# Packed host inputs, a routing split into groups of 4, 4, 3, 3, 1 and 1 tiles, a combine stage in PSUM, and no unread products in steps 0 to 4

### What does this kernel compute?

```python
x = LN(x + attention_16_heads(x))                        # 8 channels a head, qkv and output with bias
x = LN(x + softmax(x @ ctx.T * C**-0.5 + mask * -1e9) @ ctx)
x = LN(x + fp8_rounded(x / s_in) * s_in @ (w * s_w).T + bias)
q, k, v = (gelu(x @ W1 + b1) @ W2 + b2 for three W1, W2)
x = LN(x + LN(tril(q @ k.T / sqrt(128 * 256)) @ v) * ln_w + ln_b)
q = x @ Wq + bq; k = ctx @ Wk + bk; v = ctx @ Wv + bv
x = LN(x + softmax(q @ k.T * C**-0.5) @ v)
logits = x @ wg.T + bg                                    # 8 experts
weights = softmax(the two largest logits, the rest at -inf)
for e in range(8):                                        # hidden size 512
    g = x @ Wgate[e].T; u = x @ Wup[e].T
    out += (g * sigmoid(g) * u) @ Wdown[e].T * weights[:, e]
x = LN(x + out)
```

### What does the change do?

The host now hands over one array of the first constants and weights and one of the rest (rows and biases spread over all partitions), x both by rows and turned, the mask in 128 rows of 375, and the context rows padded to 128 partitions. So 33 small loads become two, PE no longer turns x, and the order of the first loads is another. The last two tiles are routed alone, one by one, and groups 3 and 4 are routed inside steps 19 and 20. Tiles 11 to 14 are scattered before the last group is routed. In the combine stage PE adds three products a tile in PSUM (identity times the token rows, and a diagonal of weights times each of the two expert rows), VectorE takes the statistics from PSUM and ScalarE normalises; there are five loads and ten stores, over groups of 2, 3, 4, 4 and 3 tiles. GpSimd makes the diagonals ahead of the expert stage. The ones in steps 0 to 4 are left out; those near the end are kept in other numbers.

```diff
...
+BACK = ((0, 2), (2, 3), (5, 4), (9, 4), (13, 3))
...
+
+GROUPS = ((0, 4), (4, 4), (8, 3), (11, 3), (14, 1), (15, 1))
+ROUTED_FROM = (9, 13, 16)
+
+
+def group_of(t):
+    return max(g for g, (first, _) in enumerate(GROUPS) if t >= first)
+
+
 def scattered_in(s):
 
-    if s < 3 * QT:
+    if s < 12 or s > 20:
         return range(0)
-    if s < STEPS - 2:
-        return range(s - 3 * QT, s - 3 * QT + 1)
-    ahead = STEPS - 2 - 3 * QT
-    return range(ahead + 2 * (s - STEPS + 2), ahead + 2 * (s - STEPS + 3)) if s < STEPS else range(ahead + 4, T)
+    return range(s - 12, s - 11) if s < 19 else (range(7, 10), range(10, 14))[s - 19]
 
...
-    g, piece = divmod(s - LAST_LAG - QT + 1, QT)
-    return (g, piece) if 0 <= g < T // QT and piece < 3 else None
-
...
-            def load_ctx(i):
-
+            def load_xT(i):
+                after(sp, pa_kv, i - U)
+                nc.sync.dma_start(xT[:, i % U, :], a["x_T"][:, i, :]).then_inc(xT_ld[i % U], 16)
+
+            def load_x(n, first, end):
+                nc.sync.dma_start(X[:, first:end, :], a["x_rows"][:, first:end, :]).then_inc(x_ld[n], 16)
+
+            def load_turned(i):
+                after(sp, p1_s, i - U, 3, 3)
+                nc.sync.dma_start(turn[i % U], a["ctx_T"][i]).then_inc(turn_ld[i % U], 16)
+
+            def load_rows(i):
                 after(sp, p1_pv, i - U)
-                nc.sync.dma_start(turn[i % U], a["ctx_T"][2 * i:2 * i + 2, :, :].rearrange("b d s -> d b s")
-                                  ).then_inc(turn_ld[i % U], 16)
-                src = a["ctx_1024"][2 * i:2 * i + 2, :, :].rearrange("b (p c) d -> p b (c d)", c=SC)
-                for p in (slice(0, WIDE), slice(WIDE, SP)):
-                    nc.sync.dma_start(nat[i % U][p].rearrange("p (b c) d -> p b (c d)", b=2), src[p]
-                                      ).then_inc(nat_ld[i % U], 16)
+                nc.sync.dma_start(nat[i % U], a["ctx_rows"][i]).then_inc(nat_ld[i % U], 16)
 
...
-            nc.sync.dma_start(qkv_w[:], a["L0_attn_qkv_w"]).then_inc(w_a, 16)
-            nc.sync.dma_start(proj_w[:], a["L0_attn_proj_w"]).then_inc(w_a, 16)
-            for v, n in ((a["L0_attn_qkv_b"][0:C], BQ), (a["L0_attn_qkv_b"][C:2 * C], BK)):
-                src, dst = col(v, n)
-                nc.sync.dma_start(dst, src).then_inc(w_a, 16)
-            for v, n in ((a["L0_attn_qkv_b"][2 * C:3 * C], R_BV), (a["L0_attn_proj_b"], R_PB)):
-                nc.sync.dma_start(rows[:, n, :], v.partition_broadcast(128)).then_inc(w_a, 16)
-            nc.sync.dma_start(mask_in, a["mask_Bx1xS2_fk0"].rearrange("b o s -> b (o s)")).then_inc(mk_in, 16)
-            sp.wait_ge(pads, 1)
+            nc.sync.dma_start(first_in[:], a["first"]).then_inc(w_a, 16)
+            nc.sync.dma_start(mask_in, a["mask"]).then_inc(mk_in, 16)
             for i in range(U):
-                load_x(i)
-            load_weights()
+                load_xT(i)
+            load_x(0, 0, U)
+            load_turned(0)
             sp.wait_ge(mk_sc, 1)
-            nc.sync.dma_start(mask_dram, mask_sc.rearrange("b c p -> b (c p)")).then_inc(mk_out, 16)
-            load_ctx(0)
+            nc.sync.dma_start(mask_dram.rearrange("b s -> (b s)").rearrange("(p n) -> p n", p=128), mask_sc).then_inc(mk_out, 16)
+            nc.sync.dma_start(rest_in[:], a["rest"]).then_inc(w_c, 16)
             sp.wait_ge(mk_out, 16)
             load_mask(0)
+            load_rows(0)
+            load_turned(1)
             load_mask(1)
-            load_ctx(1)
+            load_x(1, U, T)
+            load_rows(1)
+            sp.wait_ge(cleared, 1)
...
-            def step_g(r, u):
-                i = U * r + u
-                wait(sp, ES["c2"], i - U + 1)
-                nc.sync.dma_start(back[:, u, :, :].rearrange("p k c -> p (k c)"),
-                                  expert_out[NBLK * BLK:, :].rearrange("(p t k) c -> p t (k c)", t=T, k=TOP)[:, bass.ds(i, 1), :]
-                                  .rearrange("p i c -> p (i c)")).then_inc(gathered[u], 16)
-            pipeline(sp, step_g, 0)
+            for g, (first, n) in enumerate(BACK):
+                nc.sync.dma_start(back[:, first:first + n].rearrange("p t k c -> p (t k c)"),
+                                  expert_out[NBLK * BLK:, :].rearrange("(p t k) c -> p (t k c)", t=T, k=TOP)[:, TOP * C * first:TOP * C * (first + n)]
+                                  ).then_inc(gathered[g], 16)
+            for first, n in BACK:
+                sp.wait_ge(ES["x"], first + n)
+                for b in range(2):
+                    nc.sync.dma_start(out.rearrange("(t b) n c -> b n t c", b=2)[b][:, first:first + n, :],
+                                      X[HALF * b:HALF * b + N, first:first + n, :]).then_inc(out_st, 16)
+            sp.wait_ge(out_st, 16 * 2 * len(BACK))
 
...
-                scatter(t)
-
+            scatter(14)
+            scatter(15)
+
+
+
+            pool.wait_ge(ES["w"], 3)
+            for d, k, first, n in ((0, 0, 0, T), (1, 1, 0, SC), (2, 1, SC, T - SC)):
+                nc.gpsimd.tensor_tensor(diagonals[d], ident.unsqueeze(1).to_broadcast([128, n, 128]),
+                                        weight[:, k, first:first + n].unsqueeze(2).to_broadcast([128, n, 128]), ALU.mult).then_inc(ES["dg"], 1)
...
+            def roots(g):
+                now = slice(BACK[g][0], sum(BACK[g]))
+                pool.wait_ge(ln_mv, sum(BACK[g]))
+                nc.gpsimd.tensor_scalar(last_vare[:, now].unsqueeze(2), last_mv[:, now, 1:2], EPS, None, ALU.add).then_inc(ln_ve, 1)
+                pool.wait_ge(ln_ve, g + 1)
+                nc.gpsimd.tensor_tensor(last_rstd[:, now], last_vare[:, now], minus_half[:].to_broadcast([128, BACK[g][1]]), ALU.pow).then_inc(ln_rs, 1)
+            for g in range(len(BACK)):
+                roots(g)
 
...
+            def route_turn(g, bank):
+
+                first, n = GROUPS[g]
+                after(pe, ln[L_X1], first + n - 1, 4, 4)
+                for k in range(n):
+                    m = nc.tensor.transpose(ps[:, bank, 128 * k:128 * (k + 1)], tile(X, first + k), ident)
+                m.then_inc(RS["xt"], 1)
+
+            def route_logits(g, bank):
...
+                    (route_turn, route_logits, route_prefix)[piece](g, 2)
+                elif s == STEPS - 3:
+                    after(pe, sb_xT, T - 1)
+                    route_turn(3, 5)
+                    route_logits(3, 5)
 
...
+                    pe.wait_ge(RS["dv"], RN * 4 + 15)
+                    route_turn(4, 5)
                 if live(i4):
                     after(pe, sc_q2, i4)
...
                     after(pe, s0_PT, i3, 1, 3)
                     turn_scores(0, 3, 2)
-                if live(i0):
-                    pe.wait_ge(x_ld[i0 % U], 32 * (i0 // U + 1))
-                    after(pe, sb_xT, i2)
-                    nc.tensor.transpose(ps[:, 5, 0:128], xin[:, i0 % U, :], ident).then_inc(pa_xt, 1)
-                if s in (1, 2):
-                    keep_busy(14 - 4 * s, 7)
                 if live(i1):
...
                     turn_heads(3, 1)
-                if s == 0:
-                    keep_busy(6, 7)
                 if live(i0):
-                    after(pe, sa_xT, i0)
-                    nc.tensor.matmul(ps[:, 5, 128:256], qkv_w[:, 0:C], W["a_xT"], start=True, stop=True).then_inc(pa_q, 1)
+                    pe.wait_ge(xT_ld[i0 % U], 16 * (i0 // U + 1))
+                    after(pe, sb_xT, i2)
+                    nc.tensor.matmul(by_batch(ps[:, 5, 128:256]), qkv_w[:, 0:C], tokens(i0), start=True, stop=True).then_inc(pa_q, 1)
                 if live(i3):
                     after(pe, s0_PT, i3, 3, 3)
...
                     turn_scores(1, 4, 2)
-                if s in (1, 2):
-                    keep_busy(5, 7)
-                elif s in (3, 4):
-                    after(pe, v0_m2, i3, 1, 2)
-                    keep_busy(5 if s == 3 else 2, 2)
...
                     mix(1, i5, 0)
-                if s < 3:
-                    keep_busy((5, 2, 6)[s], 7)
-                elif s in (3, 4):
-                    after(pe, ln[L_X0], i3, 1, 4)
-                    after(pe, sd_qT, i4)
-                    keep_busy(4, 7)
...
                     nc.tensor.transpose(ps[:, 7, 128:256], W["e_on"], ident).then_inc(pe_ot, 1)
-            for s in (STEPS, STEPS + 1):
-                route(s)
-            keep_busy(40, 3)
+            keep_busy(7, 3)
+            pe.wait_ge(RS["dv"], RN * 5 + 15)
+            route_turn(5, 5)
+            keep_busy(2, 3)
+            route_logits(5, 5)
+            keep_busy(10, 3)
+            route_prefix(5, 5)
+            keep_busy(24, 3)
...
 
+            def own_rows(i):
+                nc.tensor.matmul(ps[:, i % 8, 0:C], ident, tile(X, i), start=True, stop=False)
+
+            pe.wait_ge(ES["dg"], 3)
+            pe.wait_ge(ES["y"], NBLK)
+            for i in range(7):
+                own_rows(i)
+            keep_busy(12, 7)
+            own_rows(7)
```

(127 more changed lines are left out.)

325 lines of the change are left out of this document (134 added, 191 removed).

### Where does the old version spend its time?

The page is one execution under the profiler, slowest core; times in us unless marked ns, Lnnn a source line. Parts: engine busy times, 40 slices in busy tenths (PEclk is TensorE's granted clock), DMA queues, the critical chain, the costliest instruction groups (busy, mean ns, idle before and its releaser), DMA issues.

```text
span 651.0 us, 14438 instructions
## 1 busy us (share of the span) xinstructions
PE 563.6 (87%) x5119; PEld 424.5 (65%) x5120; DVE 368.1 (57%) x1107; ACT 312.4 (48%) x646; POOL 210.6 (32%) x439
## 2 busy tenths in 40 slices
PE   7769789999999999999999999998789799999700
PEld 6646646667566566675766666566668799999600
DVE  3435266675665768766758765545336144544385
ACT  1322645656547556565484565564220366666300
POOL 2111223133133231333343334334325244444432
PEclk9988799999999999999999999998899899999955
DMA  3799930729569697275383572553200111111041
GB/s 93 217 263 273 239 87 5 234 54 312 176 194 263 185 277 223 53 207 165 82 243 93 158 206 59 181 202 94 117 16 31 50 46 45 49 49 44 24 132 54
DMA packets 33991, 89.38 MB, mean 137 GB/s; under 512 B 6144, under 2 KB 19200, under 8 KB 33680
## 3 DMA queue, kind: packets, MB, share of 16 engines
q1 hardware_dynamic: 29776, 83.31, 45.0%
q0 software_dynamic: 2144, 4.41, 2.1%
q10 hardware_dynamic: 2016, 0.92, 0.5%
HBM read 74.91 MB, written 13.70 MB: 136 GB/s over the span
## 4 chain that ended last, share of the span: by engine, by line
PE 65%; DVE 11%; ACT 6%; issue 6%; DMA 4%; POOL 3%; SPq 3%; POOLq 0%; DVEq 0%
PE ps L537 13%; PE ps L522 10%; PE ps L782 10%; PE ps L530 7%; PE ps L789 5%; DMA mbc<-mask_scaled 2%; PE ps L546 2%; PE ps L668 2%; PE ps L757 2%; PE ps L742 2%; ACT PT L810 1%; PE ps L601 1%; DVE P L1113 1%; ACT c_qk L820 1%; DVE small L1060 1%
## 5 line engine op out<-in xcount | busy, mean ns | idle before, releaser
L537 PE MATMUL ps<-big,PT 125*64 125x128 f32 x1536 | 101.5, 285 | 3.7 <-ACT w_d_qT L806 3.0
L421 POOL TENSOR_SCALAR vare<-mv 128x1 f32<-128x1 f32 x96 | 20.9, 218 | 255.7 <-DVE mv L947 255.7
L537 PEld LDWEIGHTS ps<-big,PT 125*64 125x64 f32 x1536 | 87.9, 142 | 18.6 <-issue 15.6
L810 ACT ACTIVATE PT<-ps 125x512 f32<-125x512 f32 x80 | 46.1, 596 | 54.6 <-PE ps L530 54.6
L782 PE MATMUL ps<-big 128*128 128x128 f32 x560 | 69.6, 278 | 0.0
L782 PEld LDWEIGHTS ps<-big 128*128 128x128 f32 x560 | 66.6, 195 | 0.0
L530 PE MATMUL ps<-kc,P 128*125 128x128 f32 x384 | 61.5, 298 | 5.3 <-ACT P L846 1.8
L530 PEld LDWEIGHTS ps<-kc,P 128*125 128x125 f32 x384 | 49.4, 196 | 12.7 <-ACT PT L810 7.6
L423 POOL TENSOR_TENSOR rstd<-vare,minus_half 128x1 f32<-128x1 f32 x96 | 54.0, 562 | 8.0
L913 ACT ACTIVATE big<-big 128x512 f32 x70 | 40.1, 622 | 32.8 <-PE ps L782 31.5
L522 PE MATMUL ps<-big,w_b_xT 128*64 128x500 f32 x192 | 50.6, 607 | 0.0
(11 more groups left out here) (192 smaller groups left out, 1010.7 us busy)
## 6 DMA issues: line engine op xcount, KB each, us to landing
big<-in_ctx_T SPq DMA_DIRECT2D x16, 1500.0 KB, 9.5
big<-in_ctx SPq DMA_DIRECT2D x16, 1344.0 KB
mbc<-mask_scaled SPq DMA_DIRECT2D x32, 375.0 KB, 5.4
routed<-zeros SPq DMA_DIRECT2D x4, 1935.0 KB, 19.4
big<-in_moe_T SPq DMA_DIRECT2D x2, 3072.0 KB, 10.6
big<-in_ctx SPq DMA_DIRECT2D x16, 156.0 KB
big<-routed SPq DMA_DIRECT2D x35, 64.5 KB, 1.8
big<-expert_out SPq DMA_DIRECT2D x16, 128.0 KB, 2.2
```

The costliest lines, as they stand in the source:

```text
L537: m = nc.tensor.matmul(ps[HALF * b:HALF * (b + 1), 7, 0:128], PT[n][0:SP, c, HALF * b:HALF * (b + 1)], nat[i % U][0:SP, SC * b + c, :], st ...
L810: nc.scalar.activation(PT[n][0:SP, 4 * third:4 * third + 4, :].rearrange("p c t -> p (c t)"), ps[0:SP, bank, :], ACT.Identity).then_inc(s_ ...
```

### How fast was the old version?

| What | Number |
|---|---|
| Time, median of 3 | 655.63 us |
| Profiled execution, its own time | 652.87 us |
| Span of its trace | 651.0 us |
| PE busy, over the span | 563.6 us (87%) |
| VectorE, ScalarE, GpSimd busy | 368.1, 312.4, 210.6 us |
| First product of step 0 that uses the weights (L650) starts | 10.37 us |
| First row maximum with the mask (L1113, step 2) starts | 40.21 us |
| The same in step 3 | 62.43 us |
| Last normalised tile ahead of routing (L963) | 490.58 us |
| Last scatter to the experts' table is issued | 508.73 us |
| First gate products of an expert block (L782) | 514.55 us |
| First gather of the combine stage starts to move | 618.41 us |
| Mean granted PE clock, 40 to 70 us and 70 to 100 us | 0.83, 0.89 |

### Faster or slower?

The kernel now needs 2.6% less time.

The changed kernel took 637.89 us, the median of 4 runs (636.36 to 641.81), against 655.76 us before in the same comparison (4 runs); the ratio over all runs is 0.974, with a 95% interval of 0.969 to 0.979 (the two medians alone give 0.973). It is 17.87 us faster, and 0.89 us above the forecast range. The profiled execution took 637.29 us, with a span of 635.1 us. The profiled execution before (652.87 us) lies 2.9 us under its median and this one 0.6 us under its own, so the two spans differ by 15.9 us and not by 17.87 us.

What follows compares the result with a forecast made beforehand. Four stretches, each with its own limit (products' path at the start, PE in the full pipeline, table of blocks in the last routing): 7 - 2 + 4 + 6 + 14 = 29 us off 655.63, so 626.5 us; range 616 to 637.

Steps and rivals of the forecast that it cites:

- The start: Start up to step 2's row maximum: packed loads and no turning of x save 7 us, less 2 us without ones.
- The full pipeline: Full pipeline, where PE sets the pace: one turning less a tile, about 0.3 us, gives 4 us over the run.
- The drain: Steps 19 and 20: VectorE's routing chain there costs 3 us, taken off the last routing's 9 us.
- The tail: Last routing, after the last normalised tile: shorter group chain and two scatters instead of eight save 9 us.
- The combine stage: First gather to end: gathers about 10 us with products behind, some 8 us for the last group; 14 us saved.
- The case put as the strongest against the forecast: Without ones PE's clock stays at half in steps 0 to 5, waits in steps 19 and 20 cost 8 us: near 660 us.

### Why was the prediction wrong?

The kernel became faster, as forecast, but by 17.87 us and not by 29 us. The main cause of the gain is the combine stage: PE adds in PSUM and ScalarE normalises while VectorE only takes statistics, and from the first gather to the end it takes 21.97 us where it took 32.59 us, 10.62 of the 15.9 us that the span lost. With the old combine stage put back alone the kernel took 647.04 us, against 637.89 us. What failed in the prediction was the size of three terms: the price of leaving out the unread products in the start (forecast 2 us, measured 5.85 us), the loss in the drain of the pipeline (3 us, measured 6.86 us) and the gain in the combine stage (14 us, measured 10.62 us). Point by point, with the row maximum of a step, VectorE's first pass over that step's masked scores, as a mark:

- **The start, forecast as 7 us saved less 2 us for the clock; 0.71 us was left.** The size of the saving was right, the price of leaving out the unread products of ones was not. With those products put back, and all else as in the changed kernel, the row maximum of step 5 came at 107.82 us, 6.56 us ahead of the kernel before (114.38 us). Without them it came at 113.67 us, so leaving them out costs 5.85 us there. The granted clock shows why: 0.94 over the first 115 us with them, 0.82 without. From 12 to 40 us it was 1.00 with them and 0.63 without; PE had then run 5.5 us of ones at the very start and stood idle for most of the time from there to 13.19 us. Each of these marks is one profile: four more profiles without the products, whose kernels do the same work up to that mark, had it at 112.69 to 117.60 us, all later than 107.82 us. With the products the whole kernel took 634.06 us (ratio 0.966, interval 0.963 to 0.969, against 0.969 to 0.979 without), 3.8 us less; of the 5.85 us the drain took 2 us back, at a lower clock there. I had seen in the rows of before that they hold PE for little time, and that the clock fell between 40 and 100 us even with them, and priced the rest too low. The Trainium skill, "TensorE: Matmul & The Clock Gate", Part 1, says that "the default state is throttled, and activity releases the throttle"; the traces agree, with 1.00 beside the unread products and 0.63 in their absence.
- **The full pipeline, forecast as 4 us; 2.03 us.** I had charged 0.3 us a tile for the turning of x that PE no longer does; from the row maximum of step 5 to that of step 17 it took 307.12 us instead of 309.15 us, or 0.17 us a step. The size was wrong: 0.27 to 0.33 us is the time of a single turning from start to end, while products that follow each other on PE overlap, and before, in the full pipeline, the next product started 0.11 us after the turning did (232.33 and 232.44 us). No run put the turning back alone, so that it is the cause is argued.
- **The drain (from the row maximum of step 17 to the last normalised tile), forecast as 3 us lost; 6.86 us.** I had counted only VectorE's added chain in steps 19 and 20. With the old routing put back, the stretch from the row maximum of step 17 to the last normalised tile took 66.68 us, with the new one 73.91 us. Of that, 3.2 us come from a thing that I had not looked at: 14 unread products, unchanged by the change, now stand behind a wait for VectorE's routing work. They ran in part at half clock (4.92 us, where they take 3.37 us ahead of the wait) and held up the turning of scores, which was ready. Moved ahead of that wait, they let the tile come 15.03 us after the row maximum of step 20 (that of the second cross attention, which has no mask) and not 18.22 us; left out, the clock fell to 0.50 and it was 19.68 us. The other 4.0 us of the 7.23 us were not taken apart.
- **The tail, forecast as 9 us saved; 8.87 us.** This step was right, for the reasons given: one tile in the last group and two scatters behind it bring the last scatter 10.58 us nearer to the last tile (7.57 us behind it, not 18.15 us), and the chain that ended last then runs through VectorE's table of blocks (501.44 to 505.55 us) and no longer through the scatters. From the last normalised tile to the first gate products it took 15.10 us where it took 23.97 us, and with the old routing 23.99 us.
- **The combine stage, forecast as 14 us saved; 10.62 us.** I had put products about 10 us long and an end of 8 us behind the first gather: the trace has 10.7 us (from 616.56 to 627.25 us) and 7.9 us. What I left out is the 3.4 us that the first gather takes to land, ahead of the first product at 616.56 us. That the diagonals on GpSimd hide in the expert stage was right but for 0.84 us: without them the stretch from the first gate products to the first gather took 102.49 us and not 103.33 us.

The sum of the parts is 5 + 4 - 3 + 9 + 14 = 29 us forecast, against 0.71 + 2.03 - 6.86 + 8.87 + 10.62 = 15.4 us, and 0.53 us in the expert stage: the 15.9 us between the two profiled spans. The medians lie 17.87 us apart, because the profiled execution before was 2.9 us under its median and the one after 0.6 us; those 2 us belong to no part. The two largest misses, 4.3 and 3.9 us, have in the main one root (3.85 us of the first, 3.2 us of the second): unread products were judged by the time that they take, not by the clock that they keep or by what they stand behind in PE's order. The third miss, 3.4 us, is in the main the landing. The case put as the strongest against the forecast, that the clock falls in the start and the waits in steps 19 and 20 cost more, named the right two places; they cost 5.85 and 6.86 us, far less than the 660 us given for it would need. The range of 616 to 637 us was missed by 0.89 us.

What stays open: with the unread products of step 20 moved, the drain takes 70.63 us, 3.95 us more than with the old routing (66.68 us); 1.9 us of that lie in step 20 and 2.4 us in step 19, less 0.4 us in step 18, and no run took them apart. The packed loads, the new order of loads and the dropped turning of x were not tried one by one. The unread products of the start and the moved ones of step 20 were not tried together.

### What carries over to other kernels?

Before unread products are taken out, read the granted clock of the stretch and not only their busy time: here 5.85 us of the start hung on them. When work with a wait is put into the fixed order of an engine, list what stands behind it there: fillers that cost nothing in an idle gap become a delay when the gap moves ahead of them, and moving them into the new gap took the 3.2 us out of that stretch (whole kernel 635.59 us, an interval that overlaps the 637.89 us of the changed kernel's). A stage in which one engine does nearly everything tile by tile can be worth splitting over PE, VectorE and ScalarE (here 32.59 us became 21.97 us), and its first transfer's landing has to be in the sum.

### What did the runs show of the hardware that was not expected?

- The same instructions take different times in the start from one profiled run to the next. The changed kernel and four of its variants (the unread products of step 20 left out, the old combine stage, the old routing, the unread products moved) do the same work ahead of the row maximum of step 5, and it came at 113.67, 117.60, 112.69, 117.57 and 115.13 us, with a mean clock over the first 115 us of 0.82, 0.76, 0.84, 0.76 and 0.82. The Trainium skill, "TensorE: Matmul & The Clock Gate", Part 1, calls the number of slow products at a start "run-variable"; the runs here agree. A change behind such a start has to be read from mark to mark, and even that leaves a spread: the same drain took 73.91, 73.93 and, with the unread products of the start put back, 75.90 us.
- A VectorE operation on a single column, with two inputs in SBUF, took 1.19 and 2.59 us beside GpSimd's making of the diagonals, where the median of its 35 executions is 0.16 us. The timeline of the kernel after:

```profile
510.15 3.75 POOL L490 TENSOR_TENSOR PT<-first_in,weight 128x1536 f32<-128x1536 f32 x2
...
510.32 2.59 DVE L1261 TENSOR_TENSOR place<-big,first_in 128x1 int32<-128x1 f32 x1
```

  In the kernel with the old combine stage, which has no diagonals and the same expert stage, the first two of these operations took 0.15 us each, and the stretch from the first gate products to the first gather was 0.84 us shorter. So the long times go with GpSimd's work beside them; what the two engines share there is argued and was not isolated. The Trainium skill, "VectorE: DVE Perf Modes", section "Two Vector instructions with no wait between them", names a second SBUF read interface that VectorE shares with GpSimd, through which an instruction with two SBUF inputs reads the second; the trace is in accord with it, with 2.59 us beside the diagonals and 0.15 us without them.
